# Local attention layers: one GpSimd product per query or key tile in place of two

### What does this kernel compute?

```python
def rotate_half(x):
    x1, x2 = jnp.split(x, 2, axis=-1)
    return jnp.concatenate([-x2, x1], axis=-1)

def rotary_xpos(q, k):
    ...
    q = q * cos * scale + rotate_half(q) * sin * scale
    k = k * cos / scale + rotate_half(k) * sin / scale
    return (q, k)

def _layer(x, wqkv, qs, ksc, wo, lg, lb, w1, b1, w2, b2):
    h = shift_token(x)
    q, k, v = jnp.split(h @ wqkv, 3, axis=-1)
    ...
    q = l2norm(q) * qs
    k = l2norm(k) * ksc
    q, k = rotary_xpos(q, k)
    o = local_attention(q, k, v)
    x = x + o @ wo
    ...  # layer norm, gated hidden layer, second residual

for l in range(2):
    x = _layer(x, ...)
```

### What does the change do?

The two instructions of `sin` become one over the whole tile. The output and the sine table are read as heads of two halves of 32 values; `qk` is read with the halves in falling order. The one instruction counts its semaphore up by 2, where each of the two counted by 1, so that those who wait for it are unchanged.

```diff
@@ -1535,10 +1535,9 @@
             def sin(t, i):
                 pool.wait_ge(copied[i], t.n + 1)
                 wait(pool, added_done[i], t.n - 1)
-                for j in range(2):
-                    to, of = slice(j * half, (j + 1) * half), slice((1 - j) * half, (2 - j) * half)
-                    pool.tensor_tensor(rot_sin[:, t.two, i, :, to], qk[:, t.two, i, :, of],
-                                       g.rope_l[:, t.l, t.t:t.t + 1, 2 + i, to].to_broadcast([P, LH, half]), ALU.mult).then_inc(sin_done[i], 1)
+                halves = lambda a: a.rearrange("p h (s d) -> p h s d", s=2)
+                pool.tensor_tensor(halves(rot_sin[:, t.two, i]), halves(qk[:, t.two, i])[:, :, ::-1, :],
+                                   halves(g.rope_l[:, t.l, t.t:t.t + 1, 2 + i, :].to_broadcast([P, LH, LD])), ALU.mult).then_inc(sin_done[i], 2)
 
             def add(t, name, i):
                 pool.wait_ge(sin_done[i], t.n * 2 + 2)
```

### What does the profiler show before the change?

One profiled execution on the slowest core, in us unless ns is written; L12 is line 12 of the kernel. 1 busy time (PEld: TensorE's weight loads), 2 busy tenths in 40 slices (PEclk: granted clock), 3 DMA queues, 4 the chain that ended last, 5 costly groups with the idle time before them and its releaser, 6 DMA issues.

```text
span 282.3 us, 6774 instructions; the slowest of 8 cores (279.1 to 282.3 us)
## 1 busy us (share of the span) xinstructions
PE 246.0 (87%) x2475; PEld 161.6 (57%) x2475; DVE 194.6 (69%) x463; ACT 170.9 (61%) x456; POOL 170.9 (61%) x178
## 2 busy tenths in 40 slices
PE   8779699999999999986985887897989898977993
PEld 8547254554555654473663455764766664756882
DVE  3639869789889793368867866577568777855322
ACT  2464167567566567504556586868768779856640
POOL 8000749698998988505466797758158678564200
PEclk9889879999999999999899999999999999997999
DMA  6896000000000000000110011100101100300001
GB/s 160 192 331 230 0 2 1 2 2 1 2 2 0 3 3 2 0 2 0 39 37 0 3 38 39 38 2 0 39 1 41 35 4 0 77 8 0 3 0 37
DMA packets 4256, 9.76 MB, mean 35 GB/s; under 512 B 880, under 2 KB 1808, under 8 KB 3968
## 3 DMA queue, kind: packets, MB, share of 16 engines
q1 hardware_dynamic: 4224, 9.33, 12.6%
HBM read 6.41 MB, written 0.29 MB: 24 GB/s over the span
## 4 chain that ended last, share of the span: by engine, by line
PE 63%; DVE 13%; ACT 13%; issue 7%; DMA 1%; POOL 0%; ACTq 0%; DVEq 0%
PE bank_o L665 7%; PE bank_a L1207 7%; PE bank_s L654 7%; PE bank_m L625 6%; PE bank_s L655 6%; ACT local_probs L1368 3%; PE bank_ol L1260 3%; PE bank_f L1296 3%; PE bank_sc L1237 3%; PE bank_f L1306 2%; DVE max_part L799 2%; PE bank_a L1269 2%; PE bank_o L678 2%; PE bank_p L1246 2%; PE bank_t L1222 2%
## 5 line engine op out<-in xcount | busy, mean ns | idle before, releaser
L758 ACT ACTIVATE probs<-bank_s 128x464 f32<-128x464 f32 x80 | 42.9, 557 | 17.8 <-PE bank_s L655 13.8
L799 DVE TENSOR_REDUCE max_part<-bank_m 116x1 f32<-116x512 f32 x80 | 51.0, 675 | 2.2 <-PE bank_m L625 1.8
L952 POOL TENSOR_TENSOR sums<-sums,probs 128x580 f32<-128x580 f32 x28 | 39.6, 1414 | 4.3 <-ACT probs L758 0.5
L1540 POOL TENSOR_TENSOR local_rot_sin<-local_qk,rope_l 128x256 f32<-128x256 f32 x40 | 29.4, 759 | 20.0 <-ACT local_qk L1337 20.0
L1207 PE MATMUL bank_a<-ffn,rows_hT 128*128 128x512 f32 x60 | 31.9, 625 | 6.2 <-DVE local_rot L1425 4.1
L1368 ACT ACTIVATE local_probs<-bank_sc,local_neg_max 128x128 f32<-128x128 f32 x80 | 28.2, 369 | 14.5 <-DVE local_neg_max L1461 14.5
L1555 POOL TENSOR_TENSOR local_probs<-local_probs,local_rsum 128x512 f32<-128x512 f32 x20 | 21.4, 1070 | 21.4 <-DVE local_rsum L1466 21.4
L625 PE MATMUL bank_m<-k,q 128*116 128x512 f16 x80 | 32.2, 409 | 2.3 <-DVE max_part L799 1.9
L654 PE MATMUL bank_s<-q,k 128*128 128x116 f16 (+1 forms) x128 | 32.6, 297 | 0.3 <-ACT probs L758 0.3
L655 PE MATMUL bank_s<-q,k 128*128 128x116 f16 (+1 forms) x128 | 32.2, 293 | 0.0
L952 POOL TENSOR_TENSOR sums<-probs 128x580 f32<-128x580 f32 x16 | 22.6, 1414 | 9.7 <-ACT probs L758 8.5
(11 more groups left out here) (207 smaller groups left out, 548.4 us busy)
## 6 DMA issues: line engine op xcount, KB each, us to landing
ffn<-in_ffn SPq DMA_DIRECT2D x2, 1668.0 KB, 17.3
v_mix<-v_now SPq DMA_DIRECT2D x20, 128.0 KB, 2.3
mla_vo<-in_mla_vo SPq DMA_DIRECT2D x1, 644.0 KB, 7.6
rope<-in_rope SPq DMA_DIRECT2D x1, 640.0 KB, 19.9
early<-in_early SPq DMA_DIRECT2D x1, 322.0 KB, 5.1
x<-in_x_own SPq DMA_DIRECT2D x1, 320.0 KB, 3.5
mla_qk<-in_mla_qk SPq DMA_DIRECT2D x1, 260.0 KB, 6.4
wmod<-in_wmod SPq DMA_DIRECT2D x1, 256.0 KB, 6.3
```

What stands on the lines that cost most here:

```text
L758: act.activation(out, of, ACT.Exp).then_inc(exp_done, 1)
L799: dve.tensor_reduce(max_part[0:T, u % 2, t, j:j + 1], bank_m[(u * MAXIMA + i) % NMB][0:T, :], AX.X, ALU.max, negate=True).then_inc(max_fre ...
L952: pool.tensor_tensor(sums[:, u % 2, n, :], before, probs[:, t, :], ALU.add).then_inc(sum_step, 1)
L1540: pool.tensor_tensor(rot_sin[:, t.two, i, :, to], qk[:, t.two, i, :, of], g.rope_l[:, t.l, t.t:t.t + 1, 2 + i, to].to_broadcast([P, LH, ha ...
```

### How fast was the old version?

| | |
|---|---|
| time, median of 3 runs | 284.13 us (283.85 to 284.37) |
| profiled execution | 284.05 us; span of the slowest core (core 3) 282.3 us |
| TensorE matmul busy | 246.0 us, 87% of the span |
| VectorE (DVE) busy | 194.6 us, 69% |
| ScalarE (ACT) busy | 170.9 us, 61% |
| GpSimd (POOL) busy | 170.9 us, 61%, 178 instructions |
| chain that ended last | TensorE 63%, VectorE 13%, ScalarE 13%, issue 7% |

### What was expected?

It took the local layers' chain of waits to run through TensorE, ScalarE and VectorE, with GpSimd at 0%. Of some 3 us saved on GpSimd it counted 0.3 us at the end, plus small shifts: 283.8 us, range 282.6 to 285.1.

### Did it help?

Slower: a run takes 1.3% more time than it did.

The changed kernel took 287.84 us in the median of 5 runs (287.06 to 288.03), the kernel before 283.92 us beside it (283.76 to 284.37): a ratio of 1.0132, 95% interval 1.0108 to 1.0157. It is slower by 3.9 us. The profiled execution took 287.06 us, with a span of 285.2 us on its slowest core (core 1), where that of before had 282.3 us (core 3). The ratios in this document leave out the few runs in a slower state of the chip; the medians in us count all runs, so where the two differ the ratio is the one to go by.

The account below looks back on a forecast made before the run.

Parts of the forecast that it names:

- A joined product takes about 1.27 us and saves 0.16 us: GpSimd's sine products: one of 512 elements at about 1.27 us replaces two taking 1.43 us, some 3 us in 20 tiles.
- the falling order is free: Reading the product's halves in falling order keeps rows of 32 elements, as the old products had, and costs nothing.
- The forecast 3 us less work on GpSimd: Saving 0.16 us per joined product takes some 3 us off GpSimd in 20 tiles.
- Of these little reaches the end: Of the 3 us little can reach the end, because GpSimd then waits longer for the next reciprocal or copy.
- I count 0.3 us: Six of 20 divisions and four of ten query normalisations did not wait; some come 0.16 to 0.3 us sooner, counted 0.3 us.
- only the division holds TensorE up: No instruction is listed as waiting for product or add; GpSimd's division of the probabilities holds TensorE 3.6 and 1.1 us.
- all else is small shifts either way: On top of the 0.3 us come small shifts in the order of the other engines' work, either way.
- The strongest way to end slower: Falling order makes the product 1.9 us, adding 9 to 10 us to GpSimd, some ahead of divisions; then about 285.3 us.
- the side: Whole kernel slower by over 0.2%: chance 0.23, against 0.36 for faster and 0.41 for within 0.2%.
- The change adds no work: 20 of the 40 product instructions go; the elements stay the same.

### Why was the prediction wrong?

The main cause of the 3.9 us: a GpSimd instruction and certain VectorE instructions (here two forms with two operands in SBUF, and a small `tensor_scalar`) do not run side by side; the later one waits for the whole of the earlier. A joined product holds `norm_k` (VectorE's normalisation of the keys) up until it ends (1.54 us in place of 0.98), the add behind it then holds `hn` (the normalised input of the hidden layer, 1.35 in place of 0.82), and TensorE waits 1.75 us for `hn` where it waited 0.66. That is 1.1 us. At a second place VectorE sets a floor under the sums of squares of tile 5; this instruction of 0.16 us now comes 0.11 us behind a GpSimd add in place of 0.11 us ahead of it, and lasts 1.18 us: 1.0 us more. Behind the longer wait for `hn` TensorE's granted clock falls to its lower level on four of the eight cores, where work of 2.68 us then takes 4.21, 1.5 us more, and these four are the slowest. Less 0.7 us by which the slowest core was ahead, this makes 2.9 of the 3.0 us between the two profiled executions.

With only the one product beside `norm_k` cut in two again the kernel took 1.0043 times the time of before, in place of 1.0132; with the two products of tile 5 cut as well, 1.0009; with that one product joined alone, 1.0036; with all joined and that one made to wait for `hn`, 1.0003. So the two places are shown to be the loss by runs that change them. The clock's part is read from the traces; no run changed the clock alone.

The Trainium skill states this rule on its page "SBUF — State Buffer", in "Who interferes with whom": a VectorE instruction with two inputs in SBUF contends with a GpSimd instruction that reads SBUF, as does `tensor_scalar` in a mode that uses both ports, and whoever comes second is blocked until the first is done. By that rule `norm_k` ends about its own length after the product, and the trace agrees: 0.55 us after the product's end, where it takes 0.68 us with GpSimd out of the way.

Point by point:

- *A joined product takes about 1.27 us and saves 0.16 us; the falling order is free.* Right: 1290 ns, and 738 ns for half a tile in falling order where rising order took 736; the 20 products fell from 29.4 to 25.7 us. The forecast 3 us less work on GpSimd came (170.9 to 167.9 us).
- *Of these little reaches the end; I count 0.3 us.* That little reaches it is right, but the 0.3 us did not show: with 17 products joined and the three at the two places in two pieces again the ratio is 1.0009 (0.9991 to 1.0027), where 0.3 us would be 0.9989.
- *No instruction waits for the product, only the division holds TensorE up, so all else is small shifts either way.* This step failed. It looked at waits on semaphores and at the chain, where GpSimd has 0% before and after. A wait for the other engine to finish is in neither: it lies inside the duration of a VectorE instruction. So the sum had no term for the 1.1 and the 1.0 us, nor for the clock behind a longer stop, 1.5 us. The trace of before had the sign: `norm_k`, one instruction on one shape, took between 691 and 1215 ns, and of the product's pieces, with a median of 736 ns, two took 1182, each beside a `norm_k`. The prediction took the median and did not ask about the spread.
- *The strongest way to end slower is a slow falling read, 285.3 us.* The kernel did end slower, but not in this way: the falling read cost nothing. That the side fits is luck.
- *The change adds no work and shifts others a little either way.* It left the amount of work and changed the length of a product's piece, from 0.74 to 1.29 us. For those who must wait for a piece to end, that is the size that counts; and at the floor a shift of 0.2 us against an unchanged add cost 1.0 us.

What stays open is why the clock falls on some cores behind the first place and on the others only behind the second. Each execution shows another set of cores, and in the profile of the kernel with the stop at the floor alone no core had a low clock in that stretch. The two places together cost 1.32%, more than the 0.36% with the first alone and the 0.43% with the floor alone; the clock may be what makes the difference, which no run shows.

### What carries over to other kernels?

Before two GpSimd instructions are joined, look at which VectorE instructions run beside them: in this kernel those with two operands in SBUF, and a small `tensor_scalar` in SBUF, waited for the end of the GpSimd instruction, and the chain booked that to VectorE. The sign is a spread in one shape's durations (here 0.68 to 1.54 us); its price is read at the next engine that waits: a like lengthening of another `norm_k` (1.06 to 1.41 us, tile 6) cost nothing. A wait that moves the GpSimd instruction behind the VectorE instruction on the path can be worth far more than the 0.16 us that joining saves: here it took the ratio from 1.0132 to 1.0003, with all products joined.

### What did the runs show of the hardware?

- Turns between the engines go both ways: with `norm_k` ahead of it, an add on GpSimd took 1.59 us in place of 1.27.
- A VectorE instruction of 16 elements per partition (0.16 us alone, the floor under the sums of squares) was held for 1.0 us; one that reads PSUM (the reductions of `bank_sc`, 1.28 us for two) was not held beside a GpSimd product.
- At tile 1 the floor instruction went from 0.65 to 1.20 us with the change at no cost: `norm_k` of tile 0 behind it fell from 1.22 to 0.68 us, and ended 12.0 us after the first product in both. A delay costs nothing where the next instruction would have waited anyway.
- A stop of TensorE that was 1.1 us longer cost 1.5 us more by the clock on four of eight cores (32 matmuls there took 1.78 us in place of 1.08), which is more than the stop's own 1.1 us.
